# Score blocks, value halves and turns reordered in the attention loop of a two-layer transformer kernel

**Profile.** The page is one execution under the profiler, slowest core; times in us unless marked ns, Lnnn a source line. Parts: engine busy times, 40 slices in busy tenths (PEclk is TensorE's granted clock), DMA queues, the critical chain, the costliest instruction groups (busy, mean ns, idle before and its releaser), DMA issues.

```text
span 659.0 us, 11841 instructions
## 1 busy us (share of the span) xinstructions
PE 614.3 (93%) x4298; PEld 405.0 (61%) x4298; DVE 395.3 (60%) x916; ACT 327.2 (50%) x654; POOL 251.4 (38%) x331
## 2 busy tenths in 40 slices
PE   3999999999999989999979999999999999999990
PEld 2887887888788775566666444444444445556650
DVE  5426705732670578433366989898989955743326
ACT  4523423432342234244315589898989875423322
POOL 5870561282065063413333033635253520431331
PEclk9999999999999999999979999999999999999995
DMA  6101200300189993222389994000000000031213
GB/s 223 33 1 33 97 0 6 124 1 1 33 262 298 109 261 124 87 67 81 108 254 346 304 178 4 1 2 1 2 2 1 1 2 1 17 98 53 85 57 127
DMA packets 69000, 57.40 MB, mean 87 GB/s; under 512 B 21520, under 2 KB 64400, under 8 KB 68944
## 3 DMA queue, kind: packets, MB, share of 16 engines
q1 hardware_dynamic: 66736, 50.60, 31.6%
q0 software_dynamic: 2208, 6.05, 2.5%
HBM read 30.78 MB, written 25.85 MB: 86 GB/s over the span
## 4 chain that ended last, share of the span: by engine, by line
PE 79%; DVE 9%; DMA 4%; ACT 3%; POOL 2%; issue 2%; another core or an unknown queue 1%; SPq 0%; ACTq 0%; POOLq 0%; DVEq 0%
PE psum L1670 10%; PE psum L306 9%; PE psum L308 9%; PE psum L307 9%; PE psum L1303 8%; PE psum L1642 8%; PE psum L1630 5%; PE psum L1332 4%; PE psum L1655 4%; DVE stat L655 2%; PE psum L1227 2%; PE psum L1600 2%; DVE mx L1782 1%; PE psum L1213 1%; PE psum L1220 1%
## 5 line engine op out<-in xcount | busy, mean ns | idle before, releaser
L1782 DVE TENSOR_REDUCE mx<-psum 128x1 f32<-128x512 f32 x256 | 156.6, 682 | 17.9 <-PE psum L1642 17.9
L1528 ACT ACTIVATE pr<-psum 128x512 f32<-128x512 f32 x256 | 136.5, 603 | 25.6 <-PE psum L1655 25.5
L1655 PE MATMUL psum<-qT,kT 32*128 32x512 f32 x256 | 77.5, 494 | 1.1 <-ACT pr L1528 1.1
L1670 PE MATMUL psum<-pr,vals 128*32 128x256 f32 x1024 | 77.6, 389 | 0.0
L1642 PE MATMUL psum<-kT,qT 32*128 32x512 f32 x256 | 64.4, 493 | 0.9 <-ACT qT L1495 0.7
L613 POOL DMA_INDIRECT routed_y<-yr,xg x30 | 28.7, 957 | 83.0 <-DVE yr L865 82.4
L1303 PE MATMUL psum<-w_gu,xgT 128*128 x120 | 56.4, 592 | 0.0
L1642 PEld LDWEIGHTS psum<-kT,qT 32*128 32x128 f32 x256 | 24.2, 181 | 43.7 <-DVE mx L1782 21.8
L856 DVE SCALAR_TENSOR_TENSOR h<-psum,xg,sg 128x256 f32<-128x256 f32 x30 | 14.5, 484 | 49.8 <-ACT sg L1058 49.8
L576 POOL TENSOR_TENSOR ksum_t<-k_hi 128x1024 f32<-128x1024 f32 x8 | 19.2, 2401 | 64.6 <-DVE k_lo L803 64.4
L1580 POOL CAST mp<-mx 128x16 bf16<-128x16 f32 x16 | 3.1, 197 | 105.8 <-DVE mx L1782 105.8
(11 more groups left out here) (218 smaller groups left out, 1419.0 us busy)
## 6 DMA issues: line engine op xcount, KB each, us to landing
sorted_x<-zeros SPq DMA_DIRECT2D x2, 9088.0 KB, 39.9
w_gu<-in_L_ffn_gate_w SPq DMA_DIRECT2D x16, 256.0 KB, 6.7
w_gu<-in_L_ffn_up_w SPq DMA_DIRECT2D x16, 256.0 KB, 6.5
w_d<-in_L_ffn_down_w SPq DMA_DIRECT2D x16, 256.0 KB, 6.4
xg<-sorted_x SPq DMA_DIRECT2D x30, 129.0 KB, 2.1
wk_f<-in_L_attn_Wk SPq DMA_DIRECT2D x4, 512.0 KB, 5.2
wq_f<-in_L_attn_Wq SPq DMA_DIRECT2D x4, 512.0 KB, 5.9
wv_f<-in_L_attn_Wv SPq DMA_DIRECT2D x4, 512.0 KB, 4.0
```

The source lines that it names most:

```text
L1528: nc.scalar.activation(pr[d % 3][:, j], s2_bank(d, j), ACT.Exp, scale=SCALE).then_inc(exp_ready, 1)
L1655: mm(s2_bank(d, j), kT[n // GH][rows, kc * P:(kc + 1) * P], qT2[n % 2][rows, :], start=True, stop=True).then_inc(s2_made, 1)
L1670: last = mm(ps[AV_BANK][j * VW:(j + 1) * VW, cols], vals[:, n // NKV * TB + kc, n % NKV // GH * GH + j, :], pr[d % 3][:, j, cols], start=( ...
L1782: v.tensor_reduce(mx[n % 2][:, t, j:j + 1], s1_bank(c, j), AX.X, ALU.max, negate=True).then_inc(max_read, 1)
```

**Timings so far.**

| what | value |
|---|---|
| time, median of 3 runs | 661.53 us (659.85 to 665.92) |
| profiled execution | 660.77 us, span 659.0 us |
| TensorE busy | 614.3 us, 93% of the span |
| VectorE busy | 395.3 us, 60% |
| ScalarE busy | 327.2 us, 50% |
| GpSimd busy | 251.4 us, 38% |
| maxima, L1782 | 256 instructions, 156.6 us busy |
| exponentials, L1528 | 256 instructions, 136.5 us busy |
| value halves, L1670 | 1024 matmuls, 77.6 us busy |

**Reference program.**

```python
x = x + _layernorm(_L0_attn_ref(_layernorm(x), ...))     # linear attention
x = x + _layernorm(_L0_ffn_ref(_layernorm(x), ...))      # 8 experts, top 1, and a shared one
x = x + _layernorm(_L1_attn_ref(_layernorm(x), ...))     # the block below
x = x + _layernorm(_L1_ffn_ref(_layernorm(x), ...))
def _L1_attn_ref(x, Wqkv, bqkv, Wo, bo):                 # x: 2 x 512 x 256
    qkv = jnp.einsum('bsd,df->bsf', x, Wqkv) + bqkv
    ...
    scores = jnp.einsum('bqhd,bkhd->bhqk', q, k) / np.sqrt(HEAD_DIM).astype(np.float32)
    attn = jax.nn.softmax(scores, axis=-1)
    out = jnp.einsum('bhqk,bkhd->bqhd', attn, v).reshape(bsz, seqlen, D_MODEL)
    return jnp.einsum('bsd,de->bse', out, Wo) + bo
```

**Modification.** The step's order on TensorE changes. In the loop (c < 64) the first half of the step is `scores1` and `scores2` of two heads and then the second value half of one step earlier than before (`d - 3`), and the second half is the turns, `scores1` and `scores2` of the other two heads, and the first value half of `d - 2`. The outputs' turn (`"o"`) moves from the first step of a group to the third, and VectorE reads it between its second and third maximum. ScalarE copies the group's sums after two exponentials and the turn's copy instead of ahead of the step. A fourth exponentials' buffer lies over `xT`; the last eight steps go back to three buffers, since `xT` is then written. In the tail the turns come first, both `scores2` pairs follow each other, and the ring has four banks.

```diff
@@ -104,7 +104,7 @@
         in_xn = [here[0]]
         xn_id = at("xn_id", [P, NT, D + 2], F32, here)
         xn = xn_id[:, :, 0:D]
-        in_xT = [here[0]]
+        in_xT, pr_in_xT = [here[0]], [here[0]]
         xT = at("xT", [P, KC, B * S], F32, here)
         in_y, l1_in_y = [here[0]], [here[0]]
         y = at("y", [P, NT, D], F32, here)
@@ -202,7 +202,7 @@
         expert = at("expert", [P, 16], I32, me)
 
 
-        pr = [at(f"pr{i}", [P, GH, S], F32, l1) for i in range(3)]
+        pr = [at(f"pr{i}", [P, GH, S], F32, w) for i, w in enumerate((l1, l1, l1, pr_in_xT))]
         qkv = at("qkv", [P, NT, QKV], F32, l1)
         oT = at("oT", [P, S], F32, l1)
         kT = [at(f"kT{n}", [P, S], F32R, l1) for n in range(NKT)]
@@ -1386,13 +1386,13 @@
         def turns_at(c):
 
             if c % TB == 0:
-                what = [("q1", c // TB + 1), ("o", (c - 12) // TB)]
+                what = [("q1", c // TB + 1)] + ([("o", (c - 12) // TB)] if c >= STEPS else [])
             elif c % TB == 1:
                 what = [("q2", (c - 5) // TB)]
             elif c % TB == 3:
                 what = [("k", (c + 5) // 16 if (c + 5) % 16 == 0 else NG)]
             else:
-                what = []
+                what = [("o", (c - 14) // TB)] if c < STEPS else []
             return [x_ for x_ in what if 0 <= x_[1] < (NKT if x_[0] == "k" else NG)]
 
         END = STEPS + LAG + 3
@@ -1405,26 +1405,45 @@
             return TURNS.index(what) + 1
 
         LATE_O = (STEPS - 12) // TB
-        FOR_DVE, FOR_ACT = [], []
+        TAIL_BANKS = (5, 3, 4, 7)
+        bank_of, used_before, user = {}, {}, {}
+
+        def give(banks, count, items):
+
+            for item in items:
+                bank_of[item] = banks[count[0] % len(banks)]
+                used_before[item] = user.get(bank_of[item])
+                user[bank_of[item]] = item
+                count[0] += 1
+
+        for_dve, for_act, for_tail = [0], [0], [0]
         for c_ in range(END):
             new = [x_ for x_ in turns_at(c_)]
+            late = [x_ for x_ in new if x_[0] == "o" and c_ >= STEPS]
             if c_ < STEPS:
-                FOR_DVE += [("s1", c_ * GH + j) for j in range(GH)]
-                FOR_DVE += [x_ for x_ in new if x_[0] == "o"]
-            if c_ >= LAG:
-                S2 = [("s2", s2_no(c_ - LAG, j)) for j in HEADS2] if c_ < STEPS + LAG else []
-                FOR_ACT += S2[:2] + [x_ for x_ in new if x_[0] != "o" or x_[1] >= LATE_O] + S2[2:]
-
-        SPARE = [i for i in ACT_BANKS if all(ACT_BANKS[FOR_ACT.index(("o", n)) % len(ACT_BANKS)] != i
-                                             for n in range(LATE_O, NG))][0]
+                S1 = [("s1", c_ * GH + j) for j in range(GH)]
+                give(DVE_BANKS, for_dve, S1[:2] + [x_ for x_ in new if x_[0] == "o"] + S1[2:])
+            S2 = [("s2", s2_no(c_ - LAG, j)) for j in HEADS2] if LAG <= c_ < STEPS + LAG else []
+            if c_ < STEPS:
+                turns_ = [x_ for x_ in new if x_[0] != "o"] if c_ >= LAG else []
+                give(ACT_BANKS, for_act, S2[:2] + turns_ + S2[2:])
+            else:
+                give(TAIL_BANKS, for_tail, [x_ for x_ in new if x_[0] != "o"] + S2 + late)
+
+        SPARE = [i for i in ACT_BANKS if all(bank_of[("o", n)] != i for n in range(LATE_O, NG))][0]
 
         def bank_no(item):
 
-            if item in FOR_DVE:
-                return DVE_BANKS[FOR_DVE.index(item) % len(DVE_BANKS)]
-            if item in FOR_ACT:
-                return ACT_BANKS[FOR_ACT.index(item) % len(ACT_BANKS)]
+            if item in bank_of:
+                return bank_of[item]
             return AV_BANK if item == FIRST[0] else TURN_BANK
+
+        PR_OF = [d_ % 4 if d_ < STEPS - 8 else (d_ - STEPS + 8) % 3 for d_ in range(STEPS)]
+
+        def pr_free(d):
+
+            same = [d_ for d_ in range(d) if PR_OF[d_] == PR_OF[d]]
+            return same[-1] + 1 if same else 0
 
         def att_of(n):
 
@@ -1442,17 +1461,15 @@
 
         def wait_bank(pe, item):
 
-            ring, banks = (FOR_DVE, DVE_BANKS) if item in FOR_DVE else (FOR_ACT, ACT_BANKS)
-            at_ = ring.index(item) - len(banks)
-            if at_ < 0:
+            if used_before[item] is None:
                 return
-            kind, n = ring[at_]
+            kind, n = used_before[item]
             if kind == "s1":
                 pe.wait_ge(max_read, n + 1)
             elif kind == "s2":
                 pe.wait_ge(exp_ready, n + 1)
             else:
-                wait_read(pe, ring[at_])
+                wait_read(pe, used_before[item])
 
         def wait_read(eng, what):
 
@@ -1506,26 +1523,33 @@
             for what in FIRST:
                 copy_turn(what)
             normalise(2, 1)
+            def copy_sums(c):
+
+                n = (c - 12) // TB if c % TB == 0 and c >= 12 else -1
+                if 0 <= n < NG:
+                    act.wait_ge(av_done, (n + 1) * TB)
+                    nc.scalar.activation(oT[:], ps[AV_BANK], ACT.Copy).then_inc(oT_ready, 1)
+
             for c in range(END):
                 d = c - LAG
                 if c == 2:
                     turn_copy(2, 2)
                     turn_copy(2, 3)
                     complete(1)
-                n = (c - 12) // TB if c % TB == 0 and c >= 12 else -1
-                if 0 <= n < NG:
-                    act.wait_ge(av_done, (n + 1) * TB)
-                    nc.scalar.activation(oT[:], ps[AV_BANK], ACT.Copy).then_inc(oT_ready, 1)
-                if d >= 3 and d < STEPS:
-                    act.wait_ge(av_done, d - 2)
+                if c >= STEPS:
+                    copy_sums(c)
+                if 0 <= d < STEPS and pr_free(d):
+                    act.wait_ge(av_done, pr_free(d))
                 for i, j in enumerate(HEADS2):
-                    if i == 2:
+                    if i == (2 if c < STEPS else 0):
                         for what in turns_at(c):
                             if what[0] != "o":
                                 copy_turn(what)
+                    if i == 2 and c < STEPS:
+                        copy_sums(c)
                     if 0 <= d < STEPS:
                         act.wait_ge(s2_made, s2_no(d, j) + 1)
-                        nc.scalar.activation(pr[d % 3][:, j], s2_bank(d, j), ACT.Exp, scale=SCALE).then_inc(exp_ready, 1)
+                        nc.scalar.activation(pr[PR_OF[d]][:, j], s2_bank(d, j), ACT.Exp, scale=SCALE).then_inc(exp_ready, 1)
             for t in range(TB, NT):
                 act.wait_ge(attT_made, t + 1)
                 nc.scalar.activation(xT[:, :, t * P:(t + 1) * P],
@@ -1603,7 +1627,7 @@
 
             def turn(what):
                 n = TURNS.index(what)
-                if what in FOR_DVE or what in FOR_ACT:
+                if what in bank_of:
                     wait_bank(pe, what)
                 elif n >= 2:
                     wait_read(pe, TURNS[n - 1])
@@ -1667,7 +1691,7 @@
                         pe.wait_ge(oT_ready, n)
                 cols = slice(half * S // 2, (half + 1) * S // 2)
                 for j in range(GH):
-                    last = mm(ps[AV_BANK][j * VW:(j + 1) * VW, cols], vals[:, n // NKV * TB + kc, n % NKV // GH * GH + j, :], pr[d % 3][:, j, cols],
+                    last = mm(ps[AV_BANK][j * VW:(j + 1) * VW, cols], vals[:, n // NKV * TB + kc, n % NKV // GH * GH + j, :], pr[PR_OF[d]][:, j, cols],
                               start=(kc == 0 and half == 0), stop=(kc == TB - 1), skip_group_check=True)
                 if half:
                     last.then_inc(av_done, 1)
@@ -1720,27 +1744,37 @@
                     scores1(c, 0)
                 if c < QKV_AT:
                     keep_warm(2, 3)
+                if c >= STEPS:
+                    for what in turns_at(c):
+                        if what[0] != "o":
+                            turn(what)
                 if 0 <= d < STEPS:
                     scores2(d, 0)
-                if 0 <= d - 2 < STEPS and (d - 2) % TB:
+                    if c >= STEPS:
+                        scores2(d, 1)
+                if 0 <= d - 3 and c <= STEPS:
+                    weigh(d - 3, 1)
+                if 0 <= d - 2 < STEPS and (d - 2) % TB and c > STEPS:
                     weigh(d - 2, 0)
                 for what in turns_at(c):
-                    if what[0] != "o":
+                    if c < STEPS:
                         turn(what)
                 if c < STEPS:
                     scores1(c, 1)
                 for what in turns_at(c):
-                    if what[0] == "o":
+                    if what[0] == "o" and c >= STEPS:
                         if what[1] == NG - 1:
                             keep_warm(2, SPARE)
                         turn(what)
                 if c < QKV_AT:
                     keep_warm(2, 3)
-                if 0 <= d < STEPS:
+                if 0 <= d < STEPS and c < STEPS:
                     scores2(d, 1)
                 if QKV_AT <= c < QKV_AT + TB:
```

(19 more changed lines are left out.)

**Outcome.** The edit cost 0.76% of the run time.

The changed kernel takes 665.42 us (median of 20 runs, 661.72 to 669.54) against 660.3 us (median of 20, 657.47 to 666.83): a ratio of 1.0076, 95% interval 1.0056 to 1.0097.

What follows compares the result with a forecast made beforehand. TensorE was taken to pace the loop narrowly, with VectorE and ScalarE allowing about 9.9 us a group. Groups of 10.5 save 5 us over 13 groups, the tail 2: 661.5 - 5 - 2 = 654.5 us, 647 to 664 in 8 of 10 cases.

Steps and rivals of the forecast that it cites:

- the split pair: Loop, keys' side: a turn separates a score pair from its partner, costing 0.42 us per group, given back by joining.
- a group of the loop is paced by TensorE's own work: Loop: TensorE sets the pace narrowly; every piece of a 10.90 us group of four steps is TensorE.
- the exponentials get more time: Loop: a value half between any two score blocks gives exponentials longer, so part of the 0.83 us goes.
- the 0.83 for which TensorE waits for banks: Loop: short pieces of one group in which TensorE waits for a bank ScalarE still reads, summing to 0.83 us.
- the sums' copy adds a wait, small enough for 10.5: Loop: next group's first value half waits for the copy behind two exponentials and a turn's copy; group still 10.5 us.
- the strongest way to the other side: Loop: sums' copy ends about 0.9 us late every group, tail wins nothing: 668 us; slower by over 1% given 0.13.
- the busy time of VectorE and ScalarE leaves room down to 9.9: Loop: by the two engines' busy time, 9.9 and 9.8 us, a group can't fall under about 9.9.
- the tail wins 2 us by four scores at once: Tail: four scores over four banks overlap, saving up to 0.67 us in each of six steps; counted as 2 us.

Runs made afterwards that it cites:

- the first four experiments: Changed kernel with sums' copy ahead of turn's copy, 660.79 us; that, one exponential earlier, 664.09; value halves and sums' copy put back, 662.79; new tail and fourth buffer alone, 660.55.

**Why the prediction was wrong.**

The forecast was 654.5 us, of which 5 us were to come from the loop and 2 from the tail. It came out at 665.42, slower, above the range of 647 to 664.

The main cause: in each group of the loop TensorE now idles about 0.80 us until ScalarE has copied the group's sums, 10.2 us in all, because that copy stands on ScalarE behind two exponentials and the copy of a turn. Groups went from 10.90 to 11.40 us, and twelve of them, cut at the same score block, from 131.97 to 137.88. With ScalarE's two copies swapped and nothing else, groups took 10.99 and the twelve 132.94, and the kernel 660.79 us, 1.0009 of the kernel before (0.9968 to 1.0049): the swap gave back 4.94 of the 5.91.

The step that failed is the price of that wait. Along the chain of waits of one group, the pieces of score pairs in which TensorE waits for a bank of ScalarE, the split pair among them, fell from 1.25 to 0.76 us, about as forecast. Against these 0.49 stand 1.26 for the turn's copy and the sums' copy, less the 0.43 of a score block that they hide, and 0.21 more for the value halves: 0.5 more in all, where 0.4 less was forecast.

- **That a group of the loop is paced by TensorE's own work.** Half right. TensorE was on the whole of the chain, but some of its time there was time in which it would have waited for ScalarE. In a stretch of 20 us of the loop its busy time fell from 20.00 to 18.40 and ScalarE's stayed at 18, and the kernel got slower.
- **That the score pair split by the outputs' turn cost 0.42, which joining gives back.** Not with ScalarE's copies in their old order. With the old loop and the turn moved behind the pair in the same step, the pair's 0.43 grew to 0.88 and the group from 10.90 to 11.34. TensorE waits there for a bank that ScalarE still reads, and most of the turn's 0.59 stood in that wait: the split cost about 0.14, not 0.42. Moved to another step, as in the change, the turn costs its time there: with the value halves and the sums' copy put back and the turn in its new step, a group took 11.29. In the changed kernel the joined pair did leave the chain, but the wait for the sums' copy took its place.
- **That the exponentials get more time, so that part of the 0.83 for which TensorE waits for banks goes.** Barely: 0.76 were left in a group. The eight value halves rose from 4.42 to 4.63: two in a row took 1.00 and two apart 2 x 0.57, and the one behind the wait 0.64.
- **That the sums' copy adds a wait, small enough for 10.5.** This is the term that was mis-sized. The forecast gave it no number of its own. It was priced only in the strongest way to the other side, about 0.9 us late in every group, less the 0.42 of the pair, 0.5 over 13 groups. It measured 0.80 of idle time and 0.50 more per group, so in the loop that rival was what happened. The trace shows the order at work: the group's last value half ends at 448.72, but the sums' copy starts only at 449.84, right behind the turn's copy of 449.35, and the next value half waits for it until 450.58, with the next scores behind it. The Trainium skill says of the queues of ScalarE, VectorE and GpSimd that they are strictly first in, first out, and of matmuls that they start and complete in program order (PSUM — Partial Sum Buffer, section "Engine vs sequencer instructions"), and the trace agrees.
- **That the busy time of VectorE and ScalarE leaves room down to 9.9.** No run shows it. The best order tried with the moved turn came to 10.99, 0.09 above the old one, with ScalarE busy 18.54 of 20 us.
- **That the tail wins 2 us by four scores at once.** Right: four scores take one piece of 0.44 and a step 2.68 instead of 3.48. From the 61st step to the last copy of the sums the changed kernel won 1.12, with a value half more to do there, and the kernel with the value halves put back 2.32 (33.83 to 31.51). With the old loop and the new tail the kernel took 660.55 us, a ratio of 0.9952 (0.9913 to 0.9991).

By groups: the turn's new step costs 0.39 (10.90 to 11.29), the shifted value halves with the sums' copy in its new place 0.11 (to 11.40). The parts don't add up on their own, as each shifts what ScalarE delays: with the order of ScalarE's two copies changed as well, all of it together costs 0.09.

**What to carry to other kernels.**

A piece on the chain may be time in which the engine would have waited anyway: before counting an operation between two others as a loss, look at what the next one's bank or buffer waits for, and what the engine that reads it does in that stretch. When a copy moves on a busy engine, list everything that stands ahead of it in that engine's program, price it from rows, and compare with the moment at which its consumer arrives; an urgent copy goes ahead of one that is needed a whole group later. In the loop of the kernel before, with scores in four tiles of 32 rows side by side, ScalarE and VectorE are busy 18 of 20 us, and the short waits on TensorE's chain are for banks that ScalarE reads. The Trainium skill warns that tiling speeds up TensorE but not the emptying of PSUM, and that the copies out of it may then be the bottleneck (TensorEngine Tiling (Array Packing), section "PSUM Bottleneck"). The trace agrees in so far as the wait that made this kernel slower is for such a copy on ScalarE, 10.2 us in all.

**What the runs showed of the hardware that was not expected.**

The granted clock of TensorE moves the time by as much as the change did, and differs from run to run of the same kernel. In the profiled execution after, it fell for a while just at the loop's start, from 2.4 GHz towards the lower level of 1.2 GHz; a window of 4 us (the third number from the end is the granted clock, as a share of full speed):

```profile
364.00:368.00 4.00, 3.90 (x9) 1.72 (x8) 3.28 (x6) 1.81 (x5) 0.51 (x3) 0.67 1.13 254
```

There four matmuls of the projection took 2.85 us; the same four took 1.49 in the kernel before, at 1.00. TensorE had been busy for all of the 4 us ahead of it in both kernels. In the other six kernels that were profiled the clock fell a little later: between 380 and 384 us it was 0.50 to 0.57, where the kernels before and after had 1.00. A group of four steps there took 11.58 us in the kernel before and 12.90 to 14.32 in those six. So about 1.3 to 2.7 us of each of those profiled executions come from that stretch and not from the order of the loop; the lengths of groups given here are from behind it, at 1.00.

Over whole runs, the 11 of the changed kernel with a mean clock of 0.984 to 0.988 have a median of 662.67 us, the other 9 (0.977 to 0.980) lie at 666.26 to 669.54. Of 31 runs of the kernel before that were taken beside the first four experiments, one took 3191.08 us and is left aside; the 18 at 0.985 or more have a median of 659.19 us, and the four at 0.974 or less lie at 665.65 to 666.18. At like clock the change thus costs 3.5 us, about what the two traces show, which have the same mean clock of 0.984. The rest of the 5.1 between the medians goes with the clock: nine of the 20 runs of the changed kernel had the lower one, and of the 20 runs of the kernel before that they are compared with, whose clock is not on record, only two lie above 662. Whether the change has a part in that is open: the kernel with the value halves put back had no run of ten under 0.982, the one with ScalarE's copies swapped had four.
